# First gather of a two-layer graph network: sums of a pair of tiles as features by a span of nodes, added into a ring; the root of the attention's norm on ACT

### Which function is being tuned?

```python
xn  = _layernorm(x)
agg = segment_sum(xn[src], dst, 6250)          # the first gather
h   = agg + xn
h1  = h @ W1 + b1                              # 256 -> 1024, the up projection
h1  = relu(batchnorm_over_nodes(h1)); gnn = relu(h1 @ W2 + b2)
# beside it, linear attention over the nodes, from the same xn:
xr  = rmsnorm(xn, w_norm1); q, k, v = split(xr @ w_qkv); q, k = elu(q) + 1, elu(k) + 1
hh  = xn + (q @ (k^T v) / (q @ sum(k) + 1e-6)) @ w_out + b_out
mix = hh + w_norm2 * hh / sqrt(mean(hh * hh) + 1e-6)
x   = x + gnn + mix
# then: a two-of-six mixture of experts; a second graph layer over the same edges
# with attention; a two-of-eight mixture of experts
```

### What was edited?

The first gather is rebuilt in the form of the second. Two edge tiles make a group (391 groups). The one-hot of a group covers only a window of up to 48 nodes from the group's base node. TensorE now takes the gathered rows as weights and the one-hot as the moving side: four matmuls of up to 48 columns per group, which give features by nodes. DVE adds each group's result into a ring of 20 node tiles in SBUF (accumulate); ACT zeroes the ring's tiles (zero). The node's own rows alone are turned by TensorE, and DVE adds them to the ring's columns (form_h), which takes the place of close and copy_h. In the attention, the root of the mean square moves from GpSimd (power of -0.5) to ACT (Sqrt) with a reciprocal on DVE, and the buffers AR go from 3 to 4. Steps of the timeline shift. A table and the wide iota that the old one-hot needed are gone.

```diff
-            GR, HR, SR, RG, LEAD, AR = 23, 14, 4, 12, 10, 3
-            got = ph.sb("got", [P, GR, D])
-            hot = ph.sb("hot", [P, HR, WIDE * TN])
-            own = ph.sb("own", [TN, SR, D])
-            agg = ph.sb("agg", [TN, RG, D])
+            GB, HR, SR, LEAD, AR = 12, 7, 2, 10, 4
+            got = ph.sb("got", [P, 2 * GB, D])
+            hot = ph.sb("hot", [P, HR, 2, WIN])
+            own = ph.sb("own", [TN, SR, 2, D])
+            ring = ph.sb("ring", [P, DC, RING1 + WIN])
...
-            QKV = every(2, 12, NB)
-            MIX = [QKV[-1] + 20]
-            ATT = every(MIX[0] + 6, 9, NT)
+            GROUPS = every(1, 2, NG)
+            QKV = every(0, 12, NB)
+            MIX = [QKV[-1] + 23]
+            ATT = every(MIX[0], 9, NT)
...
# GpSimd
                     def gather(k):
-                        summed.wait(e, k - GR, "sums")
-                        e.sem_inc(s_held["Pool"], 1)
-                        landed.start(e.indirect_dma_start(got[:, k % GR, :], None, xn_d[0:N, :],
-                                                          bass.IndirectOffsetOnAxis(ap=idx[:, k:k + 1], axis=0)), k % GR)
+                        if k % 2 == 0:
+                            summed.wait(e, k // 2 - GB, "sums")
+                            e.sem_inc(s_held["Pool"], 1)
+                        landed.start(e.indirect_dma_start(got[:, k % (2 * GB), :], None, xn_d[0:N, :],
+                                                          bass.IndirectOffsetOnAxis(ap=idx[:, k:k + 1], axis=0)), k // 2 % GB)
-                    def root(i):
-                        msq.wait(e, i, "ms")
-                        roots.done(e.tensor_tensor(rr[:, i % AR:i % AR + 1], ss[:, i % AR:i % AR + 1],
-                                                   neg_half[0:TN, 0:1], ALU.pow), "root")
# ACT
+                    def root(i):
+                        sqs.wait(e, i, "sq")
+                        inverse.wait(e, i - AR, "inv")
...
+                        roots.done(e.activation(rr[:, i % AR:i % AR + 1], ss[:, i % AR:i % AR + 1], ACT.Sqrt,
+                                                bias=eps[:, 0:1], scale=1.0 / D), "root")
-                    def copy_h(i):
...
+                    def zero(b):
+                        formed.wait(e, (b - RB) // 2, "h")
...
+                            ins = e.activation(part, iota[:, 0:1].unsqueeze(2).broadcast_to([P, DC, part.shape[2]]), ACT.Copy)
# DVE
-                    def make_hot(k):
-                        lo, hi = MEETS[k]
-                        n = (hi - lo + 1) * TN
-                        summed.wait(e, k - HR, "sums")
-                        ready.done(e.tensor_scalar(hot[:, k % HR, 0:n], iota4[:, 0:n], dstf[:, k:k + 1],
-                                                   -float(lo * TN), ALU.subtract, ALU.is_equal), "hot")
-                    def close(b):
...
+                    def make_hot(g):
+                        w = WINS[g]
+                        summed.wait(e, g - HR, "sums")
+                        ready.done(one_hot(e, hot[:, g % HR, :, 0:w], rel[:, g, :], w), "hot")
+
+                    def accumulate(g):
+                        at = e.value_load(base_i[0:1, g:g + 1], min_val=0, max_val=RING1 - 1)
+                        summed.wait(e, g, "sums")
+                        added.wait(e, g - 1, "add")
...
+                        to = ring[:, :, ds(at, w)]
+                        added.done(e.tensor_tensor(to, to, ps[:, g % 2, 0:DC * w].rearrange("p (c n) -> p c n", c=DC),
+                                                   ALU.add), "add")
+
+                    def form_h(i):
+                        hturn.wait(e, i, "T")
+                        up.wait(e, i - 2, "3")
+                        added.wait(e, CLOSES[2 * i + 1] // 2, "add")
...
+                        formed.done(e.tensor_tensor(hT[:, i % 2, :, :], ps[:, 4, 0:2 * BN].rearrange("p (c n) -> p c n", c=DC),
+                                                    ring[:, :, cols(2 * i, 2)], ALU.add), "h")
-                    def mean_square(i):
...
+                    def invert(i):
+                        roots.wait(e, i, "root")
+                        gate.wait(e, i - AR, "g")
+                        inverse.done(e.reciprocal(rr[:, i % AR:i % AR + 1], rr[:, i % AR:i % AR + 1]), "inv")
# TensorE
-                    def sums(k):
...
-                        for b in range(lo, hi + 1):
-                            if OPENS[b] == k:
-                                closed.wait(e, b - 2, "agg")
-                            mm = e.matmul(ps[0:TN, b % 2, 0:D], hot[:, k % HR, (b - lo) * TN:(b - lo + 1) * TN],
-                                          got[:, k % GR, :], start=(OPENS[b] == k), stop=(CLOSES[b] == k))
+                    def sums(g):
+                        w = WINS[g]
+                        landed.wait(e, g % GB, g // GB)
+                        ready.wait(e, g, "hot")
+                        added.wait(e, g - 2, "add")
+                        for c in range(DC):
+                            for j in range(2):
+                                mm = e.matmul(ps[:, g % 2, c * w:(c + 1) * w], got[:, 2 * (g % GB) + j, c * P:(c + 1) * P],
+                                              hot[:, g % HR, j, 0:w], start=(j == 0), stop=(j == 1))
```

More of the change, by code:

```diff
@@ L345, in _ @@
                              start=True, stop=True).then_inc(s_b, 1)
-                    e.wait_ge(s_g, 2)
-                    e.matmul(ps[0:1, 5, 0:2], ones[:, 0:1], bad[:, :], start=True, stop=True).then_inc(s_b, 1)
+                    e.wait_ge(s_g, 1)
+                    e.matmul(ps[0:1, 5, 0:1], ones[:, 0:1], bad[:, :], start=True, stop=True).then_inc(s_b, 1)
                 @block.gpsimd
@@ L604, in gps_kernel @@
             gw = ph.sb("gw", [TN, D])
+            eps = ph.sb("eps", [TN, 1])
             attr = ph.sb("attr", [RR, RU, 4])
@@ L621, in gps_kernel @@
                 ph.sem(n) for n in ("w", "w1", "c", "z", "d", "v", "bn", "ws", "set", "var", "inv", "parts", "wz", "wm"))
-            landed = ph.landing("got", GR)
+            landed = ph.landing("got", GB, 2)
             ready = ph.steps("ready", "hot")
             summed = ph.steps("summed", "sums")
-            own_in = ph.landing("own", SR)
-            closed = ph.steps("closed", "agg")
+            own_in = ph.landing("own", SR, 2)
+            added = ph.steps("added", "add")
+            blank = ph.steps("blank", "zero")
+            folded = ph.steps("folded", "pad")
             hturn = ph.steps("hturn", "T")
-            hcopy = ph.steps("hcopy", "T")
+            formed = ph.steps("formed", "h")
             up = ph.steps("up", "0", "1", "2", "3")
@@ L646, in gps_kernel @@
             mixed = ph.steps("mixed", "d0", "s0", "d1", "s1", "T", "mix")
-            s_m, s_one = ph.sem("m"), ph.sem("one")
+            s_m, s_one, s_eps = ph.sem("m"), ph.sem("one"), ph.sem("eps")
             a_in = ph.landing("a", AR, 3)
@@ L670, in gps_kernel @@
             for i in range(NB):
-                UPS.append(max(CLOSES[2 * i + 1] + LEAD + 3, QKV[-1] + 17 if i == 0 else UPS[-1] + 8))
+                UPS.append(max(GROUPS[CLOSES[2 * i + 1] // 2] + LEAD + 2, QKV[-1] + 20 if i == 0 else UPS[-1] + 8))
+            ZERO = [b if b < RB else UPS[(b - RB) // 2] + 3 + b % 2 for b in range(NT)]
+            for b in range(RB, NT):
+                assert ZERO[b] < GROUPS[OPENS[b - 1] // 2] + LEAD, b
             LAST_STEP = max(NTILE + LEAD + 6, UPS[-1] + 16, ATT[-1] + 36, WTS[-1] + 8)
@@ L686, in _, with load_own @@
                     off = e.value_load(own_row[0:1, 0:1], min_val=0, max_val=N)
-                    def load_own(b):
-                        closed.wait(e, b - SR, "agg")
-                        own_in.start(e.dma_start(own[:, b % SR, :], xn_d[ds(off + b * TN, TN), :]), b % SR)
+                    def load_own(i):
+                        hturn.wait(e, i - SR, "T")
+                        own_in.start_rows(e, own[:, i % SR, :, :], xn_d[ds(off + i * BN, BN), :]
+                                          .rearrange("(t p) f -> p t f", t=2), i % SR)
                     def load_xn(i):
@@ L806, in square @@
                                               accum_out=ss[:, i % AR:i % AR + 1]), "sq")
+                    def root(i):
+                        sqs.wait(e, i, "sq")
+                        inverse.wait(e, i - AR, "inv")
+                        if i == 0:
+                            e.wait_ge(s_eps, 1)
+                        roots.done(e.activation(rr[:, i % AR:i % AR + 1], ss[:, i % AR:i % AR + 1], ACT.Sqrt,
+                                                bias=eps[:, 0:1], scale=1.0 / D), "root")
                     def one_plus(i):
-                        roots.wait(e, i, "root")
+                        inverse.wait(e, i, "inv")
                         fin.wait(e, i - 1, "gh")
@@ L812, in one_plus @@
                                                scale=rr[:, i % AR:i % AR + 1]), "g")
-                    def copy_h(i):
```

(26 more changed lines are left out.)

105 lines of the change are left out of this document (47 added, 58 removed).

### What does the profiler show before the change?

The page is one execution under the profiler, slowest core; times in us unless marked ns, Lnnn a source line. Parts: engine busy times, 40 slices in busy tenths (PEclk is TensorE's granted clock), DMA queues, the critical chain, the costliest instruction groups (busy, mean ns, idle before and its releaser), DMA issues. The chain is left out here.

```text
span 3862.2 us, 51028 instructions
## 1 busy us (share of the span) xinstructions
PE 3073.4 (80%) x14179; PEld 2466.4 (64%) x14179; DVE 1770.2 (46%) x5258; ACT 1267.9 (33%) x3652; POOL 1903.7 (49%) x2070
## 2 busy tenths in 40 slices
PE   0678888787888879589941799888888887859998
PEld 0455667676777768578831366665567666647787
DVE  5223335555555546533355444445445554533333
ACT  3111111111111245233311565656544443422221
POOL 4666666666656406734422456565666666610000
PEclk9889999999999989789975677778889988979999
DMA  6534345444445446733357233333334444432221
GB/s 186 147 116 125 115 124 154 143 152 146 154 149 159 137 136 202 213 90 94 94 168 227 81 91 102 92 101 92 101 107 145 140 134 126 131 93 71 67 71 56
DMA packets 326261, 485.83 MB, mean 126 GB/s; under 512 B 101675, under 2 KB 260230, under 8 KB 325903
## 3 DMA queue, kind: packets, MB, share of 16 engines
q0 software_dynamic: 93056, 232.28, 20.8%
q1 hardware_dynamic: 222370, 237.71, 20.5%
q10 hardware_dynamic: 10575, 12.80, 1.0%
HBM read 361.69 MB, written 120.82 MB: 125 GB/s over the span
## 5 line engine op out<-in xcount | busy, mean ns | idle before, releaser
L2122 POOL DMA_INDIRECT g_got<-xm_d,idx x782 | 758.7, 970 | 512.4 <-PE ps L1778 249.2
L755 POOL DMA_INDIRECT g_got<-xn_d,idx x782 | 760.8, 973 | 420.3 <-issue 195.3
L990 PE MATMUL ps<-g_got,g_hot 128*125 128x256 f32 x2450 | 624.2, 398 | 13.2 <-issue 11.3
L1778 PEld LDWEIGHTS ps<-g_hotw,g_got 128*128 128x128 f32 x3128 | 443.6, 211 | 263.5 <-issue 260.7
L1778 PE MATMUL ps<-g_hotw,g_got 128*128 128x48 f32 (+18 forms) x3128 | 458.4, 298 | 178.5 <-DVE g_hot L1764 97.4
L990 PEld LDWEIGHTS ps<-g_got,g_hot 128*125 128x125 f32 x2450 | 478.4, 200 | 114.9 <-issue 43.4
L2175 ACT ACTIVATE g_hotw<-g_hot,g_wr 128x28 f32<-128x28 f32 (+10 forms) x1564 | 354.9, 307 | 138.9 <-DVE g_hot L1764 81.3
L2246 DVE TENSOR_TENSOR g_ring<-g_ring,ps 128x84 f32 (+10 forms) x391 | 133.6, 342 | 503.0 <-PE ps L1778 235.1
L1155 POOL TENSOR_TENSOR p_ln_rs<-p_ln_pre,neg_half 125x2 f32<-125x2 f32 x75 | 52.2, 697 | 626.2 <-DVE p_ln_pre L1150 626.2
L855 DVE TENSOR_SCALAR g_hot<-iota,dstf 128x250 f32<-128x250 f32 (+1 forms) x782 | 235.9, 348 | 23.0 <-remote 16.4
L2358 PE MATMUL ps<-g_half 128*125 128x512 f32 x400 | 222.4, 707 | 0.0
(11 more groups left out here) (327 smaller groups left out, 4823.8 us busy)
## 6 DMA issues: line engine op xcount, KB each, us to landing
h_d<-g_hid SPq DMA_DIRECT2D x25, 1000.0 KB
p_hid<-h_d SPq DMA_DIRECT2D x25, 1000.0 KB
p_xr<-jobs_d SPq DMA_DIRECT2D x54, 258.0 KB
g_got<-xn_d,idx POOLq DMA_INDIRECT x782
g_got<-xm_d,idx POOLq DMA_INDIRECT x782
g_half<-xmT_d SPq DMA_DIRECT2D x100, 125.0 KB
p_wj<-z_d SPq DMA_DIRECT2D x50, 224.0 KB
g_own<-xn_d SPq DMA_DIRECT2D x50, 125.0 KB
```

Source lines behind the costliest of these rows:

```text
L755: landed.start(e.indirect_dma_start(got[:, k % GR, :], None, xn_d[0:N, :], bass.IndirectOffsetOnAxis(ap=idx[:, k:k + 1], axis=0)), k % GR)
L990: mm = e.matmul(ps[0:TN, b % 2, 0:D], hot[:, k % HR, (b - lo) * TN:(b - lo + 1) * TN], got[:, k % GR, :], start=(OPENS[b] == k), stop=(CLO ...
L1778: mm = e.matmul(ps[:, bank, at:at + n], rows[j][:, c * P:(c + 1) * P], hotw[:, j, c * w:4 * w], start=(j == 0), stop=(j == 1))
L2122: landed.start(e.indirect_dma_start(got[:, 2 * (g % GB) + j, :], None, xm_d, bass.IndirectOffsetOnAxis(ap=idx[:, 2 * g + j:2 * g + j + 1], ...
```

### How fast was the old version?

| what | value |
|---|---|
| median of three runs | 3860.38 us |
| the profiled execution's own time | 3863.78 us |
| its span in the profile | 3862.2 us |
| PE busy, share of the span | 3073.4 us, 80% |
| DVE busy | 1770.2 us, 46% |
| ACT busy | 1267.9 us, 33% |
| POOL (GpSimd) busy | 1903.7 us, 49% |
| first and last gather of the g1 stage start near | 117 and 1320 us |

### What was expected?

The chain of gathers on GpSimd was taken to set the first gather's length, at 1.51 us per tile. At 1.35, 0.16 us less times 782 is about 125 us, giving 3735 us, range 3660 to 3850 us.

### What happened to the run time?

The kernel now needs 0.68% more time.

The change makes the kernel slower by 0.7%: 3882.65 us (median of ten runs, 3873.17 to 3898.05) against 3857.16 us for the kernel before (ten runs, 3848.21 to 3871.17). The ratio is 1.0068, with a 95% interval from 1.0049 to 1.0088. The profiled execution took 3882.74 us, its span 3881.0 us.

What follows compares the result with a forecast made beforehand.

Steps and rivals of the forecast that it cites:

- The rest, some 190 us, is stall: First gather: time above the gathers' floor, some 190 us, is GpSimd waiting mostly for buffers TensorE has not yet read.
- These should take about 229 us: First gather on TensorE: the 1564 added narrow matmuls take about 229 us, priced from the second gather's 3128 in 458 us.
- gets some 395 us free: First gather: TensorE loses 2450 matmuls (624 us), adds narrow ones (about 229 us), and so stops holding the buffers.
- DVE stays where it is: First gather on DVE: one-hots (236 us) give way to the ring's adds (134 us) and smaller one-hots, load unchanged.
- GpSimd loses its roots: First gather's stage: GpSimd's list is rid of its fifty roots; no separate size given.
- The floor of about 1.27 us per tile: First gather: 0.973 us per issue plus 0.30 us until the next, 993 us in all, is the gathers' least time.
- 1.35 us with the stalls that stay: First gather: expected pace per tile after the change, down 0.16 us from 1.51, about 125 us over 782 tiles.
- The rival: First gather takes over the second's 1.59 us per tile through TensorE, DVE and ACT coupling: about 3920 us; slower given 0.13.

### Why was the prediction wrong?

The prediction was 3735 us, 125 us faster; the kernel became 25 us slower (3882.65 us against 3857.16).

**The main cause.** The first gather's stage is held by what GpSimd's stream of indirect DMAs does to the other engines, not by TensorE's work. With the same bytes fetched by plain DMAs from SyncE's queue, all else as in the change, the kernel took 3658.79 us; with no fetching beyond the first fill of the buffers 3648.60 us; with the indirect DMAs kept and their bytes cut to a sixteenth 3877.74 us, nearly as slow as the change. The one effect on them that the traces show: while the stream ran, the recorded signals of TensorE to the engines that wait for it rose at least 1.2 us behind their matmul's end in the mean; without it, in three kernels, each rose within 0.02 us, and instructions of DVE and ACT took as long with it as without. The change eases the engines' own work by 0.6%, as the two kernels without gathers show (3648.60 and 3663.30 us, or 0.9444 and 0.9506 of the kernel before). But the stream costs 6.2% of the time under the change (about 241 us) where it cost 4.9% (about 190 us) before, and the difference, some 50 us, eats up the 24 us of easier work and makes the 25 us of loss. These are differences of whole times: 10.6 us of the loss lie behind the last gather, where TensorE had more work left, and no run splits the 50 us further. Why the loss arises is shown in parts: with the one-hot as weights and the rows as the wide moving side the loss was gone (3859.99 us, ratio 1.0007), and with a third PSUM bank between TensorE's sums and DVE's adds it nearly was (3865.53 us, 1.0012). My reading, which no run shows by itself: the narrow form takes more of TensorE and makes every group a handshake from TensorE to DVE and back, so that each delay of a signal is paid on the way.

**"The rest, some 190 us, is stall, mostly for buffers that TensorE has not yet read", since TensorE is busy 126 of 150 us. This is the step that failed.** The wait was there, its reason was not: GpSimd did wait for TensorE's sums, but not because TensorE had too much to do. With three quarters of the sums' matmuls left out TensorE was busy 80.7 of 150 us, and the kernel gained 36 us (3846.62, one run), with GpSimd at 98 gathers in 150 us: 1.53 us each, where the kernel before had 1.51. A releaser's name says whose event ended a wait, not that its work was the limit: here the events themselves came late while GpSimd gathered, by at least 1.0 us in the mean in the kernel before and 1.2 us with the change, and without gathers all within 0.02 us. The buffers were indeed nearly all taken (with the change the gathers ran some 20 tiles ahead of the sums, in 24 buffers), but less work on TensorE freed them little sooner.

**"These should take about 229 us"; TensorE "gets some 395 us free".** Mis-sized: 391 groups of four matmuls were counted as 1564, but the 3128 records of the second gather, from which the price was taken, are the same 1564 matmuls, at two records each. The sums took 507.4 us in 3128 records against 624.2 us: 117 us saved. Even these were lost: TensorE's mean granted clock fell from 0.92 to 0.73 between 100 and 1400 us, the up projection took 218.1 us where it had taken 189.8 with the same work, and TensorE's busy time from the first gather to the stage's end was 1043.00 us before and 1060.15 after.

**"DVE stays where it is", GpSimd loses its roots.** DVE did better than that: its busy time fell from 570 to 487 us, and it was not the limit. GpSimd's fifty roots are gone (54 us with the waits in front of them), and nothing came of it, because its idle time in front of the gathers grew from 420.3 to 487.2 us.

**The floor of about 1.27 us per tile, and 1.35 us with the stalls that stay.** The floor is right as a price: an unhindered gather still follows the last after 0.95 + 0.30 us. But the pace was 1.59 us per tile, and the floor isn't that of the stage: without the stream the engines alone end it at 1134 us; 782 gathers at the unhindered pace, from 79 us on, would be out by about 1064 us (an estimate, 782 times 1.26 us); together they end it at 1371 us. Two chains that would each end sooner are slower together.

**The rival.** It said that the first gather would take over the pace of the program's second gather, which already had this form: 1.59 us per tile. That came true to the digit ((755.7 + 487.2) / 782), and the gathers' busy and idle time together grew by 62 us, as it said. Its time, 3920 us, was too high: it left out that GpSimd's list loses the roots, so that the stretch from the first to the last gather's start grew by only 11 us (1236.2 to 1247.2). Its reason, the coupling of TensorE, DVE and ACT, fell as the main one: the same coupling with plain DMAs ends the stage at 1147 us. So the digit is in part luck.

**What stays open.** By which way the stream delays TensorE's signals was not tested, nor whether the results are late with them. Plain DMAs issued by GpSimd were not tried, so it is open whether it takes indirect DMAs or only GpSimd as the issuer. How the loss splits between clock, number of matmuls and handshake is open too: the wide form changes all but the last at once.

### What carries over to other kernels?

Before an engine is relieved because another one waits for it, leave out most of its work in a trial: if the pace stays, the wait isn't for that work. Where GpSimd issues a long stream of indirect DMAs, compare with the same bytes by plain DMAs from another queue; the difference (here 224 us) is what the stream costs, and leaving out three quarters of the sums' matmuls won 36 us here. A form that adds a handshake per group should have a spare buffer in it from the start (a third PSUM bank won 17 us here), and narrow 32-bit matmuls are to be costed by records of their own shape and with the clock that they leave to the rest.

### What did the runs show of the hardware?

- A stream of GpSimd's indirect DMAs slows the work of the other engines, not by its bytes: 148 or 71 GB/s gave nearly the same time (3882.65 and 3877.74 us), and 170 GB/s of plain DMAs from SyncE's queue took 224 us less.
- While the stream ran, TensorE's semaphores rose 1.2 us in the mean, or more, behind the recorded end of their matmul (1.0 us in the kernel before), and a part of the signals is missing in the trace; in three kernels without it all 697, 699 and 1043 rose within 0.02 us. The recorded signals of DVE and ACT kept to 0.02 us beside the stream.
- An indirect DMA of 128 rows of 1 KB took GpSimd 0.95 us and landed 2.6 us after the start of its issue in the median.
- With the narrow sums TensorE's granted clock was 0.63 between 750 and 900 us, where the kernel before had 0.92, though TensorE was busy almost as long (122 of 150 us against 126); with the one-hot as weights and 256 moving columns it was 0.82. With the gathers left out it was 0.70 with the narrow sums and 0.98 in the kernel before, TensorE being busy 137 of 150 us in both. The projection's matmuls of 512 columns took 932 ns a record with the narrow sums and 680 ns with the wide ones.
- Leaving out three of four narrow matmuls did not bring the clock back (0.61, with TensorE busy 81 of 150 us).
